# Small work re-placed around the attention pairs and the layer after them: modulation on GpSimd, bias in pieces, output weights ahead in the queue

### What is the reference?

```python
mod = silu(c) @ W_mod + b_mod                       # shift, scale, gate, twice
x = x + g_msa * attention(modulate(ln(x)))          # 16 heads of 64, W_qkv, W_out, b_out
x = x + g_mlp * (gelu(modulate(ln(x)) @ W1 + b1) @ W2 + b2)
xn = layer_norm(x, norm_g, norm_b)                  # second block: linear attention
q, k, v = xn @ Wq + bq, xn @ Wk + bk, xn @ Wv + bv
q, k = softmax(q, over the 16 of a head), softmax(k, over the rows)
y = q @ (k^T v), head by head
h = layer_norm(y) * (1 + scale) + shift             # from silu(c) @ emb_W + emb_b
x = x + c * (silu(h) @ out_W + out_b)
```

### What was edited?

Nothing of what is computed changes; work changes its place or its engine. The end of the modulation's arithmetic goes from VectorE to GpSimd. The first bias addition is split into four pieces in double steps 2 to 5. The load of the output weights goes ahead of the other loads of pair 1. In the pairs, VectorE's second normalisation goes from the end of double step 4 to between the two maxima of double step 5, and ScalarE's copy of the accumulator goes behind the exponential there. In the last pair of an image VectorE takes two more additions (6 and 7 of the first half), a row sum and a reciprocal come one double step earlier, and waits on the additions are split by engine. Three of the next image's value projections go from beside W1 to the second block, where the transposes and products with `cm` are now ordered by halves and the bias addition stands after the first half's scaling.

```diff
@@ -48,11 +48,10 @@
 STEP2 = STEPS // 2
-BIAS_STEP = 4
-WO_STEP = 8
-STAT_STEPS = (1, 3)
+BIAS_STEPS = (2, 3, 4, 5)
+STAT_STEPS = (1, 4)
 LEAD_STEP = 6
-VECTOR_ADDS = 9
+VECTOR_ADDS = (6, 7) + tuple(range(TT + 1, STEPS))
 NORM_STEP = 8
...
+BESIDE_W1 = {2 * n + 1: ("proj", k) for n, k in enumerate((0, 1, 3, 2))}
+BESIDE_W1[9] = ("v", 0)
 BESIDE_W2 = NEXT_UNITS[:8]
 AFTER_W2 = NEXT_UNITS[8:]
+LATE_VALUES = [("v", 1), ("v", 2), ("v", 3)]
+NEXT = [BESIDE_W1[n] for n in sorted(BESIDE_W1)] + NEXT_UNITS + LATE_VALUES
...
-    if d == 5:
+    if d == (4 if p == PAIRS - 1 else 5):
         return p, 0
     return None
@@ -408,6 +431,11 @@
             for b in range(B):
                 def pair(p, par):
                     last = p == PAIRS - 1
+                    if p == 1:
+                        sp.wait_ge(mod_done, MOD_OPS)
+                        sp.wait_ge(st_full, (b * PAIRS + p) * STEPS + 1 + ST_CREDIT)
+                        sp.dma_start(Wof[:, :, :], W_out.rearrange(rows, p=P)).then_inc(wo_ld, 16)
...
-                        sp.wait_ge(mod_done, MOD_OPS)
-                        sp.wait_ge(st_full, (b * PAIRS + p) * STEPS + 1 + ST_CREDIT)
-                        sp.dma_start(Wof[:, :, :], W_out.rearrange(rows, p=P)).then_inc(wo_ld, 16)
                     if last and b < B - 1:
...
+            def modulation_rest():
+                pool.wait_ge(mod_step, 6)
+                for b in range(B):
+                    g_.tensor_scalar(affs[:, b, 0, 1, :], mc[:, 8:10, b], 1.0, None, ALU.add).then_inc(mod_done, 1)
+                    g_.tensor_copy(affs[:, b, 1, 1, :], mc[:, 6:8, b]).then_inc(mod_done, 1)
...
+                    g_.tensor_tensor(affs[:, b, 1, 3, :], mc[:, 12:14, b], lnp[:, 3, :], ALU.mult).then_inc(mod_done, 1)
...
+                pool.wait_ge(mod_done, MOD_OPS)
...
                         if last and b < B - 1 and s == NORM_STEP:
-                            pool.wait_ge(presum_done, (g * 2 + 1) * (TT - 1) + PRESUM_CREDIT)
                             layer_norm(b + 1, 0)
-                        if s == 0 and p > 1:
+                        if s == 0 and 1 < p < PAIRS - 1:
                             attention_rest(b, p - 2)
-                        if s == 10 and last:
-                            attention_rest(b, p - 1)
-                        if s == WO_STEP and 0 < p < 7:
+                        if last and s in (6, 10):
+                            attention_rest(b, PAIRS - 3 if s == 6 else PAIRS - 2)
+                        if s == TT and 0 < p < PAIRS - 1:
                             output_weights(b, p - 1)
@@ -836,11 +860,26 @@
                     g = b * PAIRS + p
-                    n = (g * 2 + 1) * (TT - 1) + s - TT
+                    c, t = divmod(s, TT)
                     dve.wait_ge(exp_done, g * STEPS + s + 1 + EXP_CREDIT)
-                    dve.wait_ge(presum_done, n - 1 + PRESUM_CREDIT)
-                    other = pb[:, (s - 1) % 4, :, :] if s == TT + 1 else acc[:, 1, :, :]
-                    v.tensor_tensor(acc[:, 1, :, :], other, pb[:, s % 4, :, :], ALU.add).then_inc(presum_done, 1)
+                    if t == 1:
+                        dve.wait_ge(sum_full, g * 2 + c - 1 + SUM_CREDIT)
+                    else:
+                        wait_addition(dve, b, p, s - 1)
+                    other = pb[:, (s - 1) % 4, :, :] if t == 1 else acc[:, c, :, :]
+                    v.tensor_tensor(acc[:, c, :, :], other, pb[:, s % 4, :, :], ALU.add).then_inc(last_done, 1)
+                def add_bias_part(n):
+                    if n == 0:
+                        v.tensor_tensor(gbias[:, :, :], gates[:, b, 0:1, :], rowbias[:, 0:1, :], ALU.mult).then_inc(gbias_done, 1)
+                        for h in range(2):
+                            dve.wait_ge(x_ld[h], (b + 1) * 16)
+                        dve.wait_ge(gbias_done, 3 * b + 1)
+                    i = v.tensor_tensor(xs[:, 2 * n:2 * n + 2, :], xs[:, 2 * n:2 * n + 2, :],
+                                        gbias[:, :, :].to_broadcast([P, 2, D]), ALU.add)
+                    if n == 3:
+                        i.then_inc(bias_done, 1)
@@ -854,44 +893,41 @@
                         max_unit(2 * d)
                         if d == 0 and p > 0:
                             normalise(b, p - 1, 0)
+                        if d == 5 and p > 0 and not last:
+                            normalise(b, p - 1, 1)
                         max_unit(2 * d + 1)
-                        if d == 3 and p > 0:
-                            if last:
+                        if last:
+                            if d == 3:
                                 over_sums(b, p - 1, 1)
                                 normalise(b, p - 1, 1)
-                            else:
-                                over_sums(b, p - 1, 1, 0)
-                        if d == 4 and p > 0 and not last:
-                            over_sums(b, p - 1, 1, 1)
-                            normalise(b, p - 1, 1)
-                        if d == 6 and not last:
-                            over_sums(b, p, 0, 0)
-                        if d == 6 and last:
-                            over_sums(b, p, 0)
-                            normalise(b, p, 0)
-                        if d == 7 and not last:
-                            over_sums(b, p, 0, 1)
+                                add_last(p, 6)
+                                add_last(p, 7)
+                            if d in STAT_STEPS:
+                                statistics_of_next(STAT_STEPS.index(d))
+                            if d == 4:
+                                add_last(p, 9)
+                            if d == 5:
+                                over_sums(b, p, 0)
+                                add_last(p, 10)
+                                add_last(p, 11)
+                                normalise(b, p, 0)
+                            if d == 6:
+                                add_last(p, 12)
+                                add_last(p, 13)
+                            if d == 7:
+                                attention_rest(b, 0)
+                                add_last(p, 14)
+                                add_last(p, 15)
+                            continue
+                        if d in (3, 4) and p > 0:
+                            over_sums(b, p - 1, 1, d - 3)
+                        if d in (6, 7):
+                            over_sums(b, p, 0, d - 6)
                         wanted = product_beside(p, d)
                         if wanted:
                             projection(b, wanted[0], 1 - par, wanted[1], RING[b, p, wanted[1]][0])
-                        if b == 0 and p == 0 and d == 3:
-                            modulation_rest()
-                        if p == 0 and d == BIAS_STEP:
-                            v.tensor_tensor(gbias[:, :, :], gates[:, b, 0:1, :], rowbias[:, 0:1, :], ALU.mult).then_inc(gbias_done, 1)
-                            for h in range(2):
-                                dve.wait_ge(x_ld[h], (b + 1) * 16)
-                            dve.wait_ge(gbias_done, 3 * b + 1)
-                            v.tensor_tensor(xs[:, :, :], xs[:, :, :], gbias[:, :, :].to_broadcast([P, TT, D]),
-                                            ALU.add).then_inc(bias_done, 1)
-                        if last:
-                            if d in STAT_STEPS:
-                                statistics_of_next(STAT_STEPS.index(d))
-                            for s in (2 * d, 2 * d + 1):
-                                if s >= VECTOR_ADDS:
-                                    add_last(p, s)
-                            if d == 7:
-                                attention_rest(b, 0)
+                        if p == 0 and d in BIAS_STEPS:
+                            add_bias_part(BIAS_STEPS.index(d))
                 for_pairs(pair)
                 scale_rows_of_next()
@@ -995,18 +1032,19 @@
                 less_max(1)
                 dve.wait_ge(ke_done, b * 2 + 2)
                 v.reciprocal(krs, ksum).then_inc(krs_done, 1)
-                over_sum(1, 4)
                 dve.wait_ge(krs_done, b + 1)
                 for h in range(KD):
                     dve.wait_ge(ctx_full, b * 2 + h + 1)
                     v.scalar_tensor_tensor(cm[:, h, :], ps[:, h, 0:P], krs[:, h:h + 1], blockdiag[:, :],
                                            ALU.mult, ALU.mult).then_inc(ctx_done, 1)
-                add_bias(b, 2, slice(0, TT))
+                over_sum(1, 4)
                 for h in range(2):
                     for t in range(4 * h, 4 * h + 4):
                         dve.wait_ge(ya_done, b * 8 + t + 1 + 2)
                         tile_statistics(Y, t)
                     statistics(b, 3, h)
+                    if h == 0:
+                        add_bias(b, 2, slice(0, TT))
                     scale_rows(b, 3, h, Y)
                 dve.wait_ge(bias_done, 3 * b + 3)
                 for t in range(TT):
@@ -1136,10 +1175,10 @@
```

(110 more changed lines are left out.)

5 lines of the change are left out of this document (2 added, 3 removed).

### What did one profiled run look like?

One profiled execution on the slowest core, in us unless ns is written; L12 is line 12 of the kernel. 1 busy time (PEld: TensorE's weight loads), 2 busy tenths in 40 slices (PEclk: granted clock), 3 DMA queues, 4 the chain that ended last, 5 costly groups with the idle time before them and its releaser, 6 DMA issues. The chain is left out here.

```text
span 1154.8 us, 17676 instructions
## 1 busy us (share of the span) xinstructions
PE 1090.4 (94%) x6816; PEld 712.9 (62%) x6816; DVE 764.1 (66%) x1148; ACT 731.8 (63%) x862; POOL 638.0 (55%) x331
## 2 busy tenths in 40 slices
PE   6999989999999999899988998999999999989996
PEld 5655555555565553788776565655556565449985
DVE  4656656666766677765784656576766666767685
ACT  3176767767777679283245766776777777765443
POOL 2066588868777877000103675987777787811000
PEclk9999999999999999999999999999999999999999
DMA  5000010000000010201002001000000000020100
GB/s 160 19 1 10 12 45 10 1 10 10 10 2 11 10 47 2 81 1 46 1 1 83 10 1 47 10 11 1 19 1 10 11 1 1 1 74 10 38 1 37
DMA packets 27362, 24.61 MB, mean 21 GB/s; under 512 B 6416, under 2 KB 24720, under 8 KB 27280
## 3 DMA queue, kind: packets, MB, share of 16 engines
q1 hardware_dynamic: 27280, 23.49, 6.7%
HBM read 21.38 MB, written 2.10 MB: 20 GB/s over the span
## 5 line engine op out<-in xcount | busy, mean ns | idle before, releaser
L566 POOL TENSOR_TENSOR acc<-acc,pb 128x1024 f32<-128x1024 f32 x180 | 439.8, 2443 | 97.3 <-ACT pb L1122 81.2
L721 DVE TENSOR_REDUCE mpart<-ps 128x1 f32<-128x512 f32 x512 | 328.7, 684 | 202.7 <-PE ps L1295 200.5
L1122 ACT ACTIVATE pb<-ps 128x1024 f32<-128x1024 f32 x256 | 258.7, 1022 | 154.9 <-PE ps L1325 141.3
L1295 PE MATMUL ps<-pt 64*128 64x512 f32 x1536 | 236.6, 413 | 19.5 <-DVE mpart L721 19.5
L1346 PE MATMUL ps<-pb,vn 128*64 128x512 f32 x1024 | 247.5, 605 | 1.2 <-ACT o_raw L1098 1.2
L1084 ACT COPY ps<-mb 128x1024 f32<-128x1024 f32 x222 | 225.8, 1017 | 17.9 <-ACT pb L1122 0.4
L1295 PEld LDWEIGHTS ps<-pt 64*128 64x128 f32 x1536 | 134.7, 186 | 143.7 <-issue 96.7
L1325 PE MATMUL ps<-pt 64*128 64x512 f32 x1536 | 203.0, 394 | 9.5 <-ACT ps L1084 9.2
L1325 PEld LDWEIGHTS ps<-pt 64*128 64x128 f32 x1536 | 143.2, 185 | 54.5 <-ACT ps L1084 20.1
L1346 PEld LDWEIGHTS ps<-pb,vn 128*64 128x64 f32 x1024 | 62.5, 136 | 114.7 <-issue 87.0
L480 POOL TENSOR_SCALAR veps<-mv 128x4 f32<-128x4 f32 x16 | 3.2, 197 | 228.3 <-DVE mv L651 228.1
(11 more groups left out here) (159 smaller groups left out, 1623.2 us busy)
## 6 DMA issues: line engine op xcount, KB each, us to landing
wraw<-in_L_cond_W_qkv_dram SPq DMA_DIRECT2D x32, 128.0 KB, 2.2
xs<-in_x_dram SPq DMA_DIRECT2D x4, 512.0 KB, 4.5
wvraw<-in_L_cond_W_qkv_dram SPq DMA_DIRECT2D x16, 128.0 KB, 2.2
Wof<-in_L_cond_W_out_dram SPq DMA_DIRECT2D x2, 1024.0 KB, 5.4
W1s<-in_L_cond_W_dram SPq DMA_DIRECT2D x2, 1024.0 KB, 4.9
W2s<-in_L_cond_W_dram SPq DMA_DIRECT2D x2, 1024.0 KB, 7.2
out_dram<-xs SPq DMA_DIRECT2D x4, 512.0 KB, 2.6
Wm<-in_L_cond_W_mod_dram SPq DMA_DIRECT2D x2, 512.0 KB, 5.7
```

What stands on the lines that cost most here:

```text
L566: g_.tensor_tensor(acc[:, c, :, :], other, pb[:, s % 4, :, :], ALU.add).then_inc(presum_done, 1)
L721: v.tensor_reduce(mpart[:, h * TPC + t, kc:kc + 1], ring[bank], AX.X, ALU.max).then_inc(ring_free[bank], 1)
L1122: a.activation(pb[:, s % 4, :, :], st[s % 2], ACT.Exp, scale=DH ** -0.5).then_inc(exp_done, 1)
L1295: i = mm(ring[banks[h]], q[par][hs, qs], k[par][hs, ks], start=(q is qh and k is kh), stop=q is ql)
```

### What were the times without the change?

| what | value |
|---|---|
| median of 3 runs | 1160.73 us (1159.0 to 1160.87) |
| the profiled execution's own time | 1156.77 us |
| its span in the trace | 1154.8 us |
| TensorE (PE) busy | 1090.4 us, 94% |
| VectorE (DVE) busy | 764.1 us, 66% |
| ScalarE (ACT) busy | 731.8 us, 63% |
| GpSimd (POOL) busy | 638.0 us, 55% |
| chain that ended last, shares of the span | PE 34%, DVE 6%, issue 3%, ACT 2%, POOL 1% |

### Did it help?

The edit saved 2.3% of the run time.

The changed kernel takes 1133.66 us (median; 1130.3 to 1135.55) against 1159.87 us before (1158.81 to 1160.87): ratio 0.9771, 95% interval 0.9745 to 0.9797, 26.2 us faster. The forecast was 1147 us. The two profiled executions have spans of 1154.8 and 1132.0 us, so the traces account for 22.8 us; the execution profiled before was itself faster than those timed.

What follows compares the result with a forecast made beforehand. The prediction took TensorE to bound the kernel, busy 98.61 of 100 us inside the pairs. Its terms summed as 5 + 2 + 3 + 3 + 1 = 14 us of gain, giving 1147 us, range 1137 to 1157.

Steps and rivals of the forecast that it cites:

- the load of the output weights: Pair 1 of each image: loading these weights first should give back 2.5 us per image, 5 in all.
- the last pair: Last pair of each image: two more additions on VectorE and an earlier reciprocal, 0.5 us per image, 1 in all.
- The value projections: Three projections move from where TensorE is full to where it idles; of their 4.9 us, 3 were counted as gain.
- The normalisation one place later: In 12 pairs, TensorE might wait 1.30 us for the accumulator: 15.6 us lost, 1162 us; chance of slower 0.06.
- The bias in pieces: Pair 0: the bias addition in four pieces should no longer show, 1 us per image, 2 in all.
- the modulation's move: Moving the modulation's end moves small operations only: counted as 0 us.
- taking another bias addition later: After the first half's scaling, it saves 2.2 us near the kernel's end and 0.8 in image 0, 3 together.

### Why the forecast of 1147 us fell short

The forecast expected 14 us; 26.2 were measured, outside its range. The direction and the main mechanism were right, the sizes of its terms were not. Two failed above all: it priced the load of the output weights by TensorE's idle time alone, which leaves out matmuls that run slower behind a stop, and it put the last pair at almost nothing without giving a reason.

**The main cause is the load of the output weights**, the largest part of the gain. In the kernel before it stood in pair 1 behind loads that wait for later work; GpSimd waited 13.65 us for it with the row-sum additions queued behind, ScalarE's exponentials then waited for those sums, and TensorE for the exponentials and the score banks that ScalarE refills behind them. With this load alone put back, the changed kernel goes from 1133.66 to 1143.02 us, 9.4 us. In the traces the second half of pair 1 (from ScalarE's second copy of the maxima there to its first in pair 2) falls from 30.82 and 30.98 us in the two images to 26.50 and 26.51, together 8.8. The forecast had 5, because it took the difference of TensorE's idle times in two windows of 100 us (3.87 less 1.39). That is where the term went wrong: of the 4.47 us that image 1 gained, 2.48 were idle time and 1.99 were matmuls that took longer while the granted clock was 0.94 on average. The same half pair repeats in every pair, and its length beside the next pair's (30.98 against 26.75 us) would have given 4.2.

**The last pair was the worst-sized term.** The forecast saw 4.04 us of TensorE idle in 40 and counted 0.5 us per image. From the second copy of the maxima to the output product it gained 3.36 and 1.91 us, nearly all of it idle time (3.25 and 1.80), and with its plan put back alone the kernel took 1139.38 us, 5.7 more. TensorE had waited 3.19 us in image 0 (1.77 in image 1) for the last operand of the output product, which VectorE made after a reciprocal of 3.34 us and four additions. The change makes it before the last two additions. With the two extra additions kept on VectorE and only the reciprocal late again, the kernel took 1138.15 us, and TensorE's idle time in the two stretches was 8.51 us against 4.11 in the change and 9.80 with the whole plan undone. So GpSimd's relief alone is worth little, and most of the gain needs the early order on VectorE; that order without the relief was not run.

**The value projections** were to gain 3 us, with some 2 of their 4.9 not hidden. All is hidden: W1 of image 0, the first product of the perceptron, falls by 4.26 us, the second block that took them in is no longer for it (53.10 us with them, 53.41 without), and with them put back alone the kernel took 1138.69 us, 5.0 more. TensorE's idle time in the second block gives 2.6 us of this, near the forecast's 3; the rest is again busy time, at a granted clock of 0.97 with the projections and 0.94 without.

**The normalisation one place later** was the forecast's way to slower: TensorE would wait up to 1.3 us per pair for the accumulator. That wait came, 11.3 us in 14 waits. But it replaced waits for maxima and score banks, which stand at 10.4 us in all; with the normalisation put back alone they are 21.4 us, the half pairs concerned are 0.21 to 0.24 us longer, and the kernel takes 1137.43 us. The median's 3.8 us are within the spread of the runs; 0.2 us for each of 12 pairs would be 2.5.

**Two terms gained nothing.** The bias in pieces was to gain 2 us with the modulation's move free; pair 0 (from its first copy of the maxima to that of pair 1) lost 2.4. The step that failed is that the bias would no longer show in pair 0: TensorE idles there 3.77 and 3.85 us in the two images, where it idled 3.37 and 3.70. The first piece starts beside a row of four GpSimd additions and takes 2.66 us instead of 0.69. Of the 2.4 us lost, 0.55 are idle time; nearly all the rest is image 1, where the granted clock was 0.97 instead of 1.00. With the addition whole again the kernel took 1131.22 us, not to be told from the change; its idle time in pair 0 was 0.1 us less per image, and the clock was low in image 0 and full in image 1. So the pieces did not help, and whether they or the modulation's move cost more than these tenths is not shown: the modulation was not put back alone; with the bias whole, its operations on GpSimd ended 1.2 us before the next addition began, which waited for ScalarE. At the end of the kernel, 2.2 us were to be saved by taking another bias addition later. It did leave the chain, but it started 0.17 us before a small GpSimd operation, which then took 2.14 us instead of 0.19; the transposes of the last layer norm follow those of the queries after 10.46 us, where it was 10.68. All six kernels with a part put back show these 2.14 us too. From the second block's start to the end the kernel takes 1.1 us more (52.05 against 50.93): TensorE idles 0.2 us less, and its busy time is 1.4 us longer at a granted clock of 0.93 against 0.96. In other runs of the same code for that part it took 50.60 to 52.11 us, so no gain there is shown.

Partly luck is what took 2.5 us out of pair 6 of image 1. There, before, VectorE wrote the maxima in 2.88 us instead of 0.69, having begun 0.04 us after a GpSimd addition. The change shows the same meeting elsewhere: in pair 4 of image 1 that operation takes 2.90 us, begun 0.05 us after an addition, and the half pair 27.31 us where its neighbours take 26.5. Five of the six kernels with a part put back have one such meeting, in pair 3 or 4, and one has none. The operation before, then in the change:

```profile
980.10 2.88 DVE L731 TENSOR_SCALAR mlb<-mx 128x1024 f32<-128x1024 f32 x1 [0.29 <-DVE mx L727]
```

```profile
855.15 2.90 DVE L755 TENSOR_SCALAR mlb<-mx 128x1024 f32<-128x1024 f32 x1 [0.29 <-DVE mx L751]
```

What decides whether the two starts coincide, and why it cost 2.5 us in one place and 0.8 in another, is open. Luck, too, are the 1.3 us that the traces differ ahead of pair 0, where nothing was changed: with one part put back, five of six kernels take 55.17 to 55.51 us up to there, as before (55.18), and the change 53.86.

### What carries over to other kernels?

Price a stop in a repeated stage by the stage's length against a neighbour's that has no stop, between the same two instructions; idle time in a window leaves out what the slower clock adds to busy time. When two kernels' stretches are compared, put the granted clock and the idle time beside the length: a difference that is all busy time at another clock may not be the edit's. Look in an in-order queue of loads for one that stands behind a load with a later wait, and at the end of a stage put the operand the next stage reads first ahead of work whose reader comes later. Before moving a VectorE operation, read what GpSimd does at its new place.

### What did the runs show of the hardware?

VectorE and GpSimd held each other up for whole instructions. A VectorE addition of 128x512 took 0.69 us, and 2.66 beside GpSimd's row of additions; the reverse also holds, at the end of the kernel:

```profile
1109.83 2.14 POOL L503 TENSOR_SCALAR veps<-mv 128x4 f32<-128x4 f32 x1 [26.64 <-DVE mv L675]
```

```profile
1109.66 2.26 DVE L787 TENSOR_TENSOR xs<-xs,gbias 128x2048 f32<-128x2048 f32 x1
```

The small operation ends 0.05 us after the large one (1111.97 and 1111.92 us). The Trainium skill, page "SBUF — State Buffer", section "SBUF: two separate sides", says that the two engines share a pair of ports as an exclusive lock: of a VectorE operation with two inputs from SBUF and a GpSimd operation that reads SBUF, the one that starts first holds it for the whole instruction. These rows agree: the addition reads `xs` and `gbias`, and the small operation that started 0.17 us behind it had to wait for its end.

The same code did not always get the same clock. The piece from the second block to the next image's first copy of the maxima is the same in the change and in five of the kernels with a part put back. It took 53.10 us in the change and in one of the five, at a granted clock of 0.97, and 51.53 to 51.55 us in the other four, at 1.00, with the same 3.3 us of idle time. A difference of 1.5 us between two traces in such a piece is therefore not evidence of a change.
